# Dense attention: the mask by an identity matmul and plain maxima; the rows with the maxima by two transfers inside SBUF

## The chip, the cores and the metric

The kernel runs on one core of a Trainium2 chip. The core has five engines that take their instructions in order, each from its own queue: TensorE (PE, with the loads of its stationary operands as PEld), VectorE (DVE), ScalarE (ACT), GpSimd (POOL) and SyncE (SP, which here only issues transfers). They wait for each other on semaphores. The metric is the device time of one execution in microseconds (us), the median of several runs.

## The reference, cut to what matters

Two layers over 8 batches of 256 tokens with 256 features. Each layer is an attention over a context and a mixture of experts. The change is in the two attentions.

```python
def _L0_xattn_ref(q, k, v, mask, ...):          # dense, 16 heads of 16 features
    score = einsum('bhnd,bhmd->bhnm', qh, kh)
    score = where(mask, -1e9, score)             # the mask: one for all heads of a batch
    attn = softmax(score, axis=-1)
    x = einsum('bhnm,bhmd->bhnd', attn, vh)
    return x @ Wo.T + bo
def _L1_xattn_ref(query, key, value, ...):       # sparse: softmax within each 64x64 block
    scores = einsum('bhpqd,bhpkd->bhpqk', qg, kg) * scale
    attn = softmax(scores, axis=-1); ob = einsum(..., attn, vg)
    out = segment_sum(ob, rows)                  # blocks of one row of blocks are added
    return out @ Wo.T
x = x + _L0_xattn_ref(layernorm(x), ctx, ctx, mask, ...)
x = x + _L0_ffn_ref(layernorm(x), ...)
x = x + _L1_xattn_ref(layernorm(x), ctx, ctx, ...)
x = x + _L1_ffn_ref(layernorm(x), ...)
```

## The kernel before

The program is five phases, each closed by a barrier of all engines: `setup` (weights turned, masks prepared), the dense attention (`attention` with `layer` 0), the first mixture, the sparse attention (`attention` with `layer` 1), the second mixture. Nothing of one phase overlaps the next, so what a phase loses or gains goes into the whole.

An attention computes each head's scores twice. The first scores (`scores_q`, L892, matmul L901) have the queries on the partitions; DVE takes each row's maximum from them (`maximum`, L706). The second scores (`scores_k`, L912, matmul L921) have the keys on the partitions, so that their exponentials can be the moving operand of the next matmul. For these the maximum has to stand in the contraction: three bf16 parts of each query and key lie stacked in six groups of 16 rows of `qs` and `ks`, and below them rows with minus the maximum, as a high and a low bf16 part, against rows of ones (`marks`). So from the maxima to the second scores there is a chain: PE turns them (`max_turn`, L905), DVE splits them into `mp[:, 0]` and `mp[:, 1]` (`max_parts`, L724), SP moves them into the rows of `qs` (`max_rows`, L410), and PE's first `scores_k` of the batch waits on `m_rows` (L915). Before the change SP writes `mp` to a DRAM tensor `maxima` (one transfer in the dense layer, four in the sparse one, L416), waits until they have landed, and reads them back with one transfer (L418).

The work is software pipelined by batch. In step i PE goes through the 16 heads of batch i with `scores_k`, and between them runs `scores_q` for batch i+1, and the turning and the projections (`turn_x`, `turn_c`, `queries`, `keys`, `values`) for batch i+2, in a fixed order that `steps` (L348), `number` and the constants at L335 to L343 give. In the dense layer heads 0 to 3 of the first scores come first in a step, then head 0 of the second ones, `turn_x`, `turn_c`, heads 4 and 5 of the first scores, and so on. The scores have two PSUM banks, so head n+2 of the first scores waits for the maximum of head n (L899). ACT takes the exponentials (L629), POOL multiplies them by the mask in the dense layer (L463), PE multiplies by the values (`outputs`, L948), DVE divides (`normalise`, L740, L744).

The mask enters the dense first scores on DVE: one instruction for each of a head's two query tiles adds the batch's `floor` (0, or -2^30 where masked) and reduces to the maximum (L714). `floor_in` (L704) copies the batch's floor ahead of it at the start of a step, after `norm_tokens` (L664). `residual` (L753) adds the projected output to x (L758), then the bias `bo` (L761), then takes the statistics (L765).

SP's order in a step (L435) is: load the context of batch i+2, stack the second half of the heads of i+1, store the parts of i+2 to DRAM, stack their first half (twelve transfers each), then `max_rows` of i+1.

## Time and profile before

| what | us |
|---|---|
| median of 3 runs (lowest, highest) | 1068.37 (1068.27, 1069.14) |
| the profiled execution's own time | 1068.18 |
| its span | 1066.5 |
| setup | 0 to 37.5 |
| dense attention | 37.5 to 342.6 |
| first mixture | 342.6 to 542.6 |
| sparse attention | 542.6 to 826.8 |
| second mixture | 826.8 to 1066.5 |

Busy over the span: PE 818.8 us (77%), DVE 688.5 us (65%), ACT 445.7 us (42%), POOL 421.5 us (40%). These shares are means over five phases with different limits, so the stage tables count for more than they do. In a timeline row the first figure is the start, the second the length of the group, and the bracket the idle time of that engine ahead of it with what ended it. PEclk is the TensorE clock that was granted: 1.00 is 2.4 GHz, 0.50 is 1.2 GHz. The phases' ends are read from the first transfer or copy of the next one behind the barrier.

### The profile page before, as it was taken

The numbers are of one execution on the slowest core, as the hardware profiler recorded it, in microseconds if no ns is written. First come the engines' busy times: TensorE is split into PE (matmuls) and PEld (weight loads), VectorE is DVE, ScalarE is ACT, GpSimd is POOL, SyncE is SP. The second block draws the span as 40 slices with busy tenths as digits, with TensorE's granted clock in tenths as the row PEclk, the third lists the DMA queues.
The fourth block names the chain that finished last, engine by engine and source line by source line (L and its number), as shares of the span: only waits on it lengthen the run. The fifth ranks groups of instructions, "written<-read, shape, count | busy, mean of one in ns | idle before, by whom it ended". The sixth has DMA issues, their size and how long they took to land. (4 is left out here: it accounts for less than half of the span.)

```text
span 1066.5 us, 19891 instructions
## 1 busy us (share of the span) xinstructions
PE 818.8 (77%) x6138; PEld 612.7 (57%) x6139; DVE 688.5 (65%) x1862; ACT 445.7 (42%) x727; POOL 421.5 (40%) x407
## 2 busy tenths in 40 slices
PE   2657877877875769999635789989886729999964
PEld 1424544554442769999522556656544719999951
DVE  4477789888867622222254589879986665666648
ACT  4424333443442244444122556646653315555520
POOL 1005566656785022222121255535544014555520
PEclk9868899999998579999856899989998559999987
DMA  6054434334420211111215654434420311222244
GB/s 187 23 149 124 97 102 129 108 100 95 120 81 18 83 30 36 40 35 30 76 48 149 138 131 132 124 97 141 139 79 1 129 21 54 71 69 73 70 133 135
DMA packets 128491, 95.90 MB, mean 90 GB/s; under 512 B 16565, under 2 KB 121301, under 8 KB 128214
## 3 DMA queue, kind: packets, MB, share of 16 engines
q1 hardware_dynamic: 104518, 58.22, 20.7%
q10 hardware_dynamic: 18336, 21.56, 6.3%
q0 software_dynamic: 5568, 15.25, 4.7%
q8 instruction: 36, 0.59, 0.2%
q14 instruction: 33, 0.27, 0.1%
HBM read 67.66 MB, written 27.15 MB: 89 GB/s over the span
## 5 line engine op out<-in xcount | busy, mean ns | idle before, releaser
L629 ACT ACTIVATE a_pt<-ps 128x512 f32<-128x512 f32 x256 | 145.0, 598 | 213.9 <-PE ps L921 197.8
L463 POOL TENSOR_TENSOR a_pt<-a_pt,a_counts 128x512 int32<-128x512 int32 x128 | 166.7, 1328 | 125.6 <-ACT a_pt L629 125.1
L1540 PE MATMUL ps<-f_xsT,f_w 128*128 128x128 f32 x1232 | 150.7, 279 | 0.0
L901 PE MATMUL ps<-a_ks,a_qs 96*128 96x256 bf16 x512 | 100.8, 308 | 64.0 <-DVE a_m L714 42.8
L1540 PEld LDWEIGHTS ps<-f_xsT,f_w 128*128 128x128 f32 x1232 | 146.2, 196 | 0.1
L1570 PE MATMUL ps<-w,f_hT 128*128 x616 | 142.8, 380 | 2.1 <-DVE f_y L1399 1.3
L1194 POOL DMA_INDIRECT results<-f_y,f_target x58 | 58.9, 1016 | 161.6 <-DVE f_y L1401 104.1
L1372 DVE TENSOR_TENSOR f_hT<-ps,f_b 128x512 f32<-128x512 f32 (+1 forms) x58 | 50.2, 866 | 111.1 <-PE ps L1540 110.1
L1570 PEld LDWEIGHTS ps<-w,f_hT 128*128 128x128 f32 x616 | 112.6, 190 | 15.8 <-issue 2.9
L751 DVE RECIPROCAL a_sums<-a_sums 128x128 f32<-128x128 f32 x128 | 112.8, 918 | 7.0 <-ACT a_out L583 7.0
L921 PE MATMUL ps<-a_qs,a_ks 99*128 99x256 bf16 (+1 forms) x512 | 97.0, 284 | 25.9 <-DMA a_qs<-maxima 14.5
L722 DVE TENSOR_REDUCE a_m<-ps 128x8 f32<-128x512 f32 x128 | 81.2, 677 | 52.2 <-PE ps L901 51.1
L714 DVE CUSTOM_DVE_ANT_0 ps<-ps,a_floor 128x256 f32<-128x256 f32 x256 | 100.3, 451 | 17.5 <-issue 17.5
L901 PEld LDWEIGHTS ps<-a_ks,a_qs 96*128 96x128 bf16 x512 | 42.5, 104 | 118.4 <-DVE a_m L714 64.4
L1179 POOL DMA_INDIRECT f_xs<-normed,f_source x58 | 59.1, 1019 | 103.4 <-DVE f_source L1365 80.5
L1224 ACT COPY f_w<-w 128x1024 f32 (+1 forms) x58 | 76.7, 1325 | 26.7 <-issue 16.7
L1235 ACT ACTIVATE f_hT<-f_hT 128x512 f32<-128x512 f32 (+1 forms) x58 | 44.7, 770 | 88.6 <-DVE f_hT L1372 88.6
L921 PEld LDWEIGHTS ps<-a_qs,a_ks 99*128 99x128 bf16 (+1 forms) x512 | 45.9, 101 | 61.7 <-ACT a_pt L629 21.9
L948 PE MATMUL ps<-a_pt,a_vz 128*32 128x256 f32 x1024 | 71.6, 399 | 5.8 <-POOL a_pt L463 4.5
L948 PE MATMUL ps<-a_pt,den_ones 128*32 128x256 f32 x1024 | 69.7, 391 | 0.0
L471 POOL TENSOR_TENSOR a_sums<-a_sums,a_times 128x256 f32<-128x256 f32 x32 | 23.3, 728 | 102.2 <-DVE a_sums L751 102.0
L948 PEld LDWEIGHTS ps<-a_pt,den_ones 128*32 128x32 f32 x1024 | 34.5, 114 | 24.0 <-issue 3.4
(228 smaller groups left out, 1266.2 us busy)
## 6 DMA issues: line engine op xcount, KB each, us to landing
w<-in_L_ffn_W ACTq DMA_DIRECT2D x32, 512.0 KB, 4.4
parts<-a_parts SPq DMA_DIRECT2D x32, 384.0 KB, 3.1
a_qs<-parts SPq DMA_DIRECT2D x192, 64.0 KB, 2.8
a_ks<-parts SPq DMA_DIRECT2D x192, 64.0 KB, 2.7
a_ctx<-in_ctx SPq DMA_DIRECT2D x16, 256.0 KB, 3.1
normed<-f_xn SPq DMA_DIRECT2D x8, 512.0 KB, 3.0
x<-in_x ACTq DMA_DIRECT2D x1, 2048.0 KB, 17.4
w<-results SPq DMA_DIRECT2D x4, 512.0 KB, 6.0
```

The lines of the kernel that those rows point to most:

```text
L463: nc.gpsimd.tensor_tensor(bits, bits, counts[p][:, :], ALU.mult).then_inc(s["p"], 1)
L629: nc.scalar.activation(pt[:, n % PB, :], ps_st[:, n % 2, :], ACT.Exp).then_inc(s["p" if sparse else "exp"], 1)
L714: op = nc.vector.tensor_tensor_reduce(out=scores, in0=scores, scale=1.0, scalar=-2 * NEG, op0=ALU.add, op1=ALU.max, in1=floor[:, t, :], ac ...
L722: nc.vector.tensor_reduce(dst, src, AX.X, ALU.max).then_inc(s["max"], 1)
L751: nc.vector.reciprocal(quarter, quarter).then_inc(s["rec"], 1)
L901: op = nc.tensor.matmul(ps_s[:, n % 2, t * S:(t + 1) * S], qs[p][0:SROWS, head(n), t * P:(t + 1) * P], ks[p][0:SROWS, head(n), :], start=T ...
L921: op = nc.tensor.matmul(ps_st[:, n % 2, t * S:(t + 1) * S], ks[p][0:KROWS, head(n), t * P:(t + 1) * P], qs[p][0:KROWS, head(n), :], start= ...
L948: op = nc.tensor.matmul(out, lhs, rhs, start=start, stop=stop, tile_position=(0, 32 * g), skip_group_check=not sparse)
L1179: nc.gpsimd.indirect_dma_start(out=xs[q][:, :], out_offset=None, in_=xn_dram[:, :], in_offset=bass.IndirectOffsetOnAxis(ap=source[:, j:j + ...
L1224: nc.scalar.copy(w1[p][:, :], c.w1[:, bass.ds(e * (KT * F), KT * F)]).then_inc(s["w1"], 1)
L1540: op = nc.tensor.matmul(ps_h[p][:, f * P:(f + 1) * P], w1[p][:, k * F + f * P:k * F + (f + 1) * P], xsT[p][:, k, :], start=k == 0, stop=k ...
L1570: op = nc.tensor.matmul(ps_y, hT[p][:, f, :], c.w2[:, bass.ds(e * (FT * D) + f * D, D)], start=f == 0, stop=f == FT - 1)
```

## The change

In the dense layer the floor is added by PE: behind each of a head's two first score matmuls comes a second one into the same PSUM region, with a bf16 identity as the stationary and the batch's floor as the moving operand, its address formed from the batch's number. DVE then takes both maxima with one plain reduction, as in the sparse layer; `floor_in` is gone, with the copy that it made. The bias `bo` is split in setup into three bf16 parts on three partitions, and enters the output projection as one more matmul for each query tile; DVE's addition of it is gone. In both layers SP moves `mp` straight into the rows of `qs`, in two transfers per batch, the high part as soon as it is there and the low part behind it; the rows of the sparse layer therefore stand in another order (part first, then block), and `marks` is built for that order.

```diff
@@ setup
+            sp.wait_ge(s["bo_step"], 5)
+            sp.dma_start(c.bo3[:, :], bo_part[:, :, :]).then_inc(s["bo_out"], 16)
             sp.wait_ge(s["unseen"], 1)
             sp.dma_start(c.unseen_dram.rearrange("(o b) k -> o (b k)", o=1), unseen[:, :]).then_inc(s["unseen_out"], 16)
             sp.wait_ge(s["unseen_out"], 16)
             sp.wait_ge(s["bias"], 6 * 16)
+            sp.wait_ge(s["bo_out"], 16)
...
+            dve.wait_ge(s["bias"], 6 * 16)
+            bo, rest = c.bo[0:1, :], bo_rest[:, :]
+            nc.vector.tensor_copy(bo_part[:, 0, :], bo).then_inc(s["bo_step"], 1)
+            dve.wait_ge(s["bo_step"], 1)
+            nc.vector.tensor_tensor(rest, bo, bo_part[:, 0, :], ALU.subtract).then_inc(s["bo_step"], 1)
...
+            nc.vector.tensor_copy(bo_part[:, 2, :], rest).then_inc(s["bo_step"], 1)
             dve.wait_ge(s["wt"], 8)
@@ attention
             def max_rows(b, p):
-                ready, left, sent = counts(b + 1, 16 * b, 16 * NC * (b + 1))
-                sp.wait_ge(s["m_parts"], ready)
-                if later(b):
-                    sp.wait_ge(s["m_rows"], left)
-                for n in range(NC):
-                    sp.dma_start(c.max_dram[n].rearrange("a h q -> h a q"), mp[n * H:(n + 1) * H, :, :]).then_inc(s["m_sent"], 16)
-                sp.wait_ge(s["m_sent"], sent)
-                sp.dma_start(qs[p][SROWS:FALL, :, :], c.max_dram[0:NC].rearrange("n a h q -> (n a) h q")).then_inc(s["m_rows"], 16)
+                step, ready, read = counts(b + 1, b + 1, H * (b - 1))
+                if later(b, 2):
+                    sp.wait_ge(s["st_ps"], read)
+                for a, (split, at) in enumerate((("m_step", step), ("m_parts", ready))):
+                    row = SROWS + a * NC
+                    sp.wait_ge(s[split], at)
+                    sp.dma_start(qs[p][row:row + NC, :, :], mp[0:NC * H, a, :]).then_inc(s["m_rows"], 16)
...
-            def floor_in(b):
-                if later(b):
-                    dve.wait_ge(s["max"], H * b)
-                nc.vector.tensor_copy(floor[:, :, :], c.floor[:, bass.ds(QT * b, QT), :]).then_inc(s["floor"], 1)
...
             def maximum(b, n):
-                if not sparse:
-                    if n == 0:
-                        dve.wait_ge(s["floor"], b + 1)
-                    dve.wait_ge(s["s_ps"], H * b + n + 1)
-                    nc.vector.memset(tick[:, n:n + 1], 0.0)
-                    for t in range(QT):
-                        scores = ps_s[:, n % 2, t * S:(t + 1) * S]
-                        op = nc.vector.tensor_tensor_reduce(out=scores, in0=scores, scale=1.0, scalar=-2 * NEG, op0=ALU.add, op1=ALU.max,
-                                                            in1=floor[:, t, :],
-                                                            accum_out=m[:, t, head(n):head(n) + 1])
-                    op.then_inc(s["max"], 1)
-                    return
                 dve.wait_ge(s["s_ps"], H * b + n + 1)
...
             def max_parts(b):
                 dve.wait_ge(s["mT_ps"], b + 1)
                 if later(b):
-                    dve.wait_ge(s["m_sent"], 16 * NC * b)
+                    dve.wait_ge(s["m_rows"], 32 * b)
...
             def residual(b):
                 nc.vector.tensor_tensor(x, x, y, ALU.add).then_inc(s["y"], 1)
-                if not sparse:
-                    dve.wait_ge(s["y"], b + 1)
-                    nc.vector.tensor_tensor(x, x, c.bo[:, :].unsqueeze(1).broadcast_to([P, QT, D]), ALU.add).then_inc(s["x_new"], 1)
...
             def scores_q(b, p, n):
                 for t in range(QT):
                     op = nc.tensor.matmul(ps_s[:, n % 2, t * S:(t + 1) * S], qs[p][0:SROWS, head(n), t * P:(t + 1) * P],
-                                          ks[p][0:SROWS, head(n), :], start=True, stop=True)
+                                          ks[p][0:SROWS, head(n), :], start=True, stop=sparse)
+                    if not sparse:
+                        op = nc.tensor.matmul(ps_s[:, n % 2, t * S:(t + 1) * S], c.identb[:, :],
+                                              c.floor[:, bass.ds(QT * b + t, 1), :].rearrange("p o k -> p (o k)"), start=False, stop=True)
...
             def scores_k(b, p, n):
-                    pe.wait_ge(s["m_rows"], 16 * (b + 1))
+                    pe.wait_ge(s["m_rows"], 32 * (b + 1))
...
             def project_out(b, p, t, qf_count):
+                if not sparse:
+                    op = nc.tensor.matmul(M0[:, t * D:(t + 1) * D], c.ones[0:3, :], c.bo3[:, :], start=False, stop=True)
...
@@ end of attention's PE block
+            for t in range(0 if sparse else QT):
+                op = nc.tensor.matmul((M0, M1)[t][:, 0:D], c.ones[0:3, :], c.bo3[:, :], start=False, stop=True)
```

PE, dense layer, at the head of the loop over steps, before: heads 0 to 3 of the first scores (L901), head 0 of the second (L921), then `turn_x`. Two rows are one head.

```order
L901 MATMUL ps<-a_ks,a_qs 128x256 [waits a0_max]
L901 MATMUL ps<-a_ks,a_qs 128x256
L899 REGISTER_ALU
L901 MATMUL ps<-a_ks,a_qs 128x256 [waits a0_max]
L901 MATMUL ps<-a_ks,a_qs 128x256
L917 ISA [waits a0_m_rows]
L919 ISA [waits a0_fall0]
L921 MATMUL ps<-a_qs,a_ks 128x256 [waits a0_exp]
L921 MATMUL ps<-a_qs,a_ks 128x256
L854 ISA
L849 MATMUL ps<-ident,a_xn 128x128 [waits a0_m_parts,set_wt]
```

The same place in the changed kernel, the last of the four heads and what follows it (L891 and L894 are the first scores and the floor, L914 the second scores, L839 `turn_x`).

```order
L889 REGISTER_ALU
L891 MATMUL ps<-a_ks,a_qs 128x256 [waits a0_max]
L894 MATMUL ps<-floor,identb 128x256
L891 MATMUL ps<-a_ks,a_qs 128x256
L894 MATMUL ps<-floor,identb 128x256
L908 REGISTER_ALU
L910 ISA [waits a0_m_rows]
L912 ISA [waits a0_fall0]
L914 MATMUL ps<-a_qs,a_ks 128x256 [waits a0_exp]
L914 MATMUL ps<-a_qs,a_ks 128x256
L844 ISA
L839 MATMUL ps<-ident,a_xn 128x128 [waits a0_m_parts,set_dup]
```

Each head has four matmuls where it had two, and nothing else stands between the heads; the order of the pieces is the old one. The waits and their places are the same.

DVE, dense layer, at the head of the same loop, before: `norm_tokens` (L664), the copy of the floor (L704), and the maximum of the first head (L711, L714), which is two adding reductions with an accumulator read behind each.

```order
L664 TENSOR_SCALAR a_xn<-x,mv,a_rstd 128x256
L703 ISA
L704 ISA [waits a0_max]
L704 COPY a_floor<-floor 128x512
L710 REGISTER_ALU [waits a0_floor,a0_mT_ps]
L711 MEMSET a_tick 1x1 [waits a0_s_ps]
L714 ISA ps,a_m<-ps,a_floor 128x256
L714 ISA a_m 128x1
L714 ISA ps,a_m<-ps,a_floor 128x256
L714 ISA a_m 128x1
```

The same place in the changed kernel (L679 is `norm_tokens`, L719 the reduction).

```order
L679 TENSOR_SCALAR a_xn<-x,mv,a_rstd 128x256
L796 REGISTER_ALU
L716 ISA [waits a0_mT_ps]
L719 TENSOR_REDUCE a_m<-ps 128x2 [waits a0_s_ps]
L716 REGISTER_ALU
L719 TENSOR_REDUCE a_m<-ps 128x2 [waits a0_s_ps]
```

The copy is gone, and a head is one instruction instead of five.

SP, sparse layer, first batch, before: the last stack of the keys (L407), the writes of the maxima (L416), the read (L418), and the next context (L386).

```order
L407 DMA a_ks<-parts 16x8x256 x5
L416 DMA maxima<-a_mp 16x2x256 [waits a0_m_parts]
L416 DMA maxima<-a_mp 16x2x256 x3
L418 DMA a_qs<-maxima 8x4096 [waits a0_m_sent]
L386 DMA a_ctx<-in_ctx 128x2x256 [waits set_mask]
```

SP, the same place of the changed kernel (L422 the stack, L433 the rows with the maxima, L401 the context). Semaphores are reused from phase to phase, so a name in brackets can be that of an earlier phase.

```order
L422 DMA a_ks<-parts 16x8x256 x5
L433 DMA a_qs<-a_mp 4x16x256 [waits a0_m_step]
L433 DMA a_qs<-a_mp 4x16x256 [waits a0_m_parts]
L401 DMA a_ctx<-in_ctx 128x2x256 [waits set_bias]
```

Five transfers with a wait for landing in between have become two without one; the context of the next batch stands directly behind them.

## Rows read from the trace of the kernel before

**Rows 1.** Stages: us, busy (count) of PE, PEld, DVE, ACT, POOL; PEclk, DMA, GB/s

```profile
64.90:80.00 15.10, 10.12 (x34) 2.38 (x34) 13.59 (x83) 0.00 (x0) 0.00 (x0) 0.50 0.50 139
148.00:182.00 34.00, 26.46 (x234) 16.94 (x234) 29.67 (x104) 13.90 (x25) 21.04 (x17) 0.95 0.41 111
```

**Rows 2.** The same view, around the start of one dense step, 2 or 4 us

```profile
151.00:153.00 2.00, 1.22 (x6) 0.76 (x7) 2.00 (x14) 0.00 (x0) 0.00 (x0) 0.75 0.57 158
153.00:155.00 2.00, 2.00 (x11) 1.88 (x11) 0.69 (x4) 1.18 (x2) 0.99 (x1) 0.50 0.50 145
155.00:157.00 2.00, 2.00 (x12) 1.61 (x11) 1.61 (x10) 1.67 (x3) 0.68 (x2) 0.90 0.07 20
...
161.00:165.00 4.00, 3.23 (x21) 2.53 (x20) 3.97 (x16) 1.44 (x3) 1.60 (x2) 1.00 0.31 100
```

**Rows 3.** Groups of DVE, dense stage: busy us, mean ns, idle before

```profile
L714 DVE CUSTOM_DVE_ANT_0 ps<-ps,a_floor 128x256 f32<-128x256 f32 x256 | 100.3, 451 | 17.5 <-issue 17.5
...
L744 DVE TENSOR_TENSOR a_oT<-ps,a_rec 128x256 f32<-128x256 f32 x16 | 6.8, 424 | 0.5
```

**Rows 4.** Group of DVE, sparse stage

```profile
L722 DVE TENSOR_REDUCE a_m<-ps 128x8 f32<-128x512 f32 x128 | 81.2, 677 | 52.2 <-PE ps L901 51.1
```

**Rows 5.** Single lines: duration ns shortest, median, longest; first and last start

```profile
L704 DVE COPY a_floor<-floor x8: 274/1348/1349, 62.6 to 282.5; 128x512 bf16<-128x512 bf16 x4, 128x512 bf16 x4
...
L761 DVE TENSOR_TENSOR x<-x,bo x8: 692/1095/10511, 141.6 to 340.1; 128x512 f32<-128x512 f32 x4, 128x512 f32 x4
```

**Rows 6.** Groups of PE, dense stage first, sparse stage second

```profile
L901 PE MATMUL ps<-a_ks,a_qs 96*128 96x256 bf16 x256 | 52.1, 313 | 47.9 <-DVE a_m L714 42.8 <-DMA a_ks<-parts 3.9 <-issue 1.1
...
L921 PE MATMUL ps<-a_qs,a_ks 104*128 104x256 bf16 x256 | 47.6, 280 | 18.8 <-DMA a_qs<-maxima 13.8 <-ACT a_pt L629 4.8
```

**Rows 7.** Timeline of one dense step

```profile
148.85 1.35 DVE L704 COPY a_floor<-floor 128x512 bf16 x1
...
151.41 0.39 PE L901 MATMUL ps<-a_ks,a_qs 96*128 96x256 bf16 x2 [3.60 <-DVE a_m L714]
...
160.40 0.61 PE L901 MATMUL ps<-a_ks,a_qs 96*128 96x256 bf16 x4
...
178.31 1.74 DVE L740 RECIPROCAL a_rec<-ps 128x256 f32<-128x256 f32 x1
...
180.43 2.57 DVE L664 TENSOR_SCALAR a_xn<-x,mv,a_rstd 128x256 f32 x2
```

**Rows 8.** Timeline of PE: the floor in setup; matmuls with computed addresses

```profile
29.52 1.92 PE L256 MATMUL ps<-floor,ones 128*128 128x256 bf16 x16
...
443.57 3.62 PE L1570 MATMUL ps<-w,f_hT 128*128 x16
```

**Rows 9.** Timeline of the end of setup

```profile
33.46 0.32 SPq L134 DMA_DIRECT2D unseen_keys<-unseen  x1
...
33.78 1.22 DVE L224 COPY woT<-ps 128x1024 f32<-128x1024 f32 x1 [0.59 <-PE ps L267]
34.65 1.87 ACT L180 CAST kept<-ps 128x2048 bf16<-128x2048 f32 x1 [1.22 <-PE ps L275]
```

**Rows 10.** Timeline of the sparse stage, where steps begin

```profile
590.78 0.61 PE L921 MATMUL ps<-a_qs,a_ks 104*128 104x256 bf16 x2 [2.74 <-DMA a_qs<-maxima]
...
613.34 1.81 SPq L416 DMA_DIRECT2D maxima<-a_mp  x4
...
616.10 1.04 DVE L664 TENSOR_SCALAR a_xn<-x,mv,a_rstd 128x256 f32<-128x256 f32 x2
...
618.88 0.39 PE L921 MATMUL ps<-a_qs,a_ks 104*128 104x256 bf16 x2 [2.87 <-DMA a_qs<-maxima]
...
790.89 0.61 PE L921 MATMUL ps<-a_qs,a_ks 104*128 104x256 bf16 x4 [1.26 <-DMA a_qs<-maxima]
```

**Rows 11.** Transfers: count, size of one, median us from issue to landing

```profile
maxima<-a_mp SPq DMA_DIRECT2D x40, 16.0 KB, 1.8
...
a_ks<-unseen_keys ACTq DMA_DIRECT2D x8, 8.0 KB, 2.6
```

More of the change, by code:

```diff
@@ L116, in setup @@
         row = st.enter_context(nc.sbuf_tensor("row", [P, 1], I32))
-        s = sems(nc, "set", "raw ident identb one dup wt_ps wt bias x mask cst odd ones every keep keepdiag floor floorT_ps allowed masks_ps unseen unseen_out kept_ps kept stat")
+        s = sems(nc, "set", "bo_step bo_out raw ident identb one dup wt_ps wt bias x mask cst odd ones every keep keepdiag floor floorT_ps allowed masks_ps unseen unseen_out kept_ps kept stat")
         block = st.enter_context(nc.Block())
@@ L323, in attention @@
             fall = mp[32:33, 0, :]
[L324 to L325 removed]
+            names += " counts"
         s = sems(nc, f"a{layer}", names)
@@ L803, in _ @@
                 if has_max:
-                    if not sparse:
-                        floor_in(i + 1)
                     dve.wait_ge(s["mT_ps"], i + 1)
```

32 lines of the change are left out of this document (18 added, 14 removed).

## The prediction, made before the changed kernel was run

> **What bounds the kernel now.** I read the stages first, since the five phases are walled off by barriers. Three of them are touched: setup, the dense and the sparse attention. A full dense step lasts 34.0 us with DVE busy for 29.67 and PE for 26.46 [rows 1], so DVE is near its limit and PE is not far off. Next came the groups: PE's largest idle time in the dense stage, 42.8 us, is ahead of the first scores and ends with a maximum on DVE [rows 6]. The timeline shows where most of it sits: at the start of each step PE waits 3.60 us for the first maximum, behind the two instructions of norm_tokens and the copy of the floor [rows 7]. The same place viewed by the clock: after that pause the granted clock is 0.75, 0.50 and 0.90 in three successive 2 us windows, while PE is 100% busy in two of them [rows 2]. So the pause is paid twice, as idle time and as 1.7 us of full-clock work lost in the 6 us behind it (0.25 x 2 + 0.50 x 2 + 0.10 x 2). In the sparse stage PE waits 13.8 us for the rows with the maxima [rows 6], once at each of the eight steps' beginnings: 2.74 us at the first, 2.87 at the second, 1.26 at the last [rows 10].
>
> **The change part by part.** I sum against the profiled execution's own time, 1068.18 us; it is 0.2 below the median of 1068.37, so the forecast needs no shift.
>
> *Setup.* The last copy of DVE ends at 35.00 (33.78 + 1.22) [rows 9]. Behind it come five operations on one partition, each waiting for the one before. A two-input operation of 256 columns takes 0.42 us [rows 3]; I take that for all five as an upper bound and 1.8 us as the value, so the parts stand at 36.8. SP then issues the transfer of the parts, and its in-order queue holds the unseen keys behind it, which before were sent at 33.46 [rows 9]. Two issues at 0.3 us and a landing of 1.8 to 2.6 us [rows 11] give 39.2 to 40.0. What ended the phase before was the ACT copy at 36.52 (34.65 + 1.87) [rows 9]; POOL, PE and ACT all wait at the barrier. Cost: +2.7 to +3.5, nothing hides it; I take +2.7, since the small write of 1.8 us is the nearer row.
>
> *The first batch's 16 heads* run before the loop, with PE at granted clock 0.50 for all of 15.1 us and DVE busy for 13.59 [rows 1]. A head cost DVE 0.78 us (100.3 us over 128 heads) [rows 3] and costs 0.63 as a plain reduction (81.2 over 128) [rows 4]; some 0.80 with its waits before. Four matmuls take PE's place as the limit. A floor matmul of 256 columns costs at most 0.12 us at full clock (16 in 1.92) [rows 8]; I take 0.11, and 0.22 at half. With two banks, two heads need a reduction, four matmuls, the array's delay of some 0.17 us (0.39 for two matmuls of 0.11) and two handovers of 0.05: 1.4 us at full clock, 1.85 at half. That is 0.70 or 0.93 a head against 0.80: -1.6 to +2.1 in all.
>
> Which one depends on whether PE at some 90% busy (1.7 of 1.85) is granted the higher clock: in the row at 0.50 it was busy for 67% (10.12 of 15.10) [rows 1], in a window at 1.00 for 81% (3.23 of 4.00) [rows 2]. The Trainium skill (TensorE: Matmul & The Clock Gate, Part 1: The HAM clock gate) says that the slow clock is the default and that activity releases it; by that the stretch would end with a gain of some 1 us. The 67% row speaks against counting on it, since the work there is as regular. I take +0.5 for the stretch.
>
> *A full dense step (five of them, steps 1 to 5).* First stretch, from the end of norm_tokens at 148.9 to the eighth head of the first scores at 160.40, 11.5 us [rows 7]: PE sets the pace here. The copy of the floor goes with its handover, -1.5 (it takes 1.35 us, against 0.27 at its shortest [rows 5]). The pause falls from 3.6 to some 1.1 to 1.5 us; I take it to leave the clock at 1.00, as the 0.77 us of idle time in the window from 161 to 165 did [rows 2], so -1.7. The first reduction is 0.2 shorter. Six heads bring two floor matmuls each: 12 x 0.11 = +1.3. Sum -2.1.
> Second stretch, from 160.40 to the end of the next norm_tokens at 183.0, 22.6 us [rows 7]: DVE sets it. The addition of bo, 1.10 us in the median [rows 5], goes: -1.2 with its handover. Eight maxima save 0.15 each, -1.2. Against that stand +0.2 for the eighth head's floor matmuls and +0.3 for head 15, whose scores wait for a maximum and now take longer; and a new wait: the second-last division (at 178.31 [rows 7]) needs the outputs that PE now finishes later relative to DVE, which I put at +0.8. Sum -1.1.
> Together -3.2; I take -2.6, since DVE's instructions get longer in some places, by 0.27 to 1.35 for the copy and 0.69 to 10.5 for the addition [rows 5], which I lay to POOL working beside them, and where they do shifts with the order in time. Five steps: -13.0. The bounds are -3.2 a step and +0.9. The upper one is a floor matmul at 0.23 us, from the nearest row with addresses computed on the queue, 16 in 3.62 [rows 8], which has twice the array work: 32 x 0.11 more is +3.5. The addition of bo on PE is two matmuls a step, 0.2 us beside DVE's work.
>
> *Step 0 and step 6* lack part of the work, and DVE is less loaded; I take -1.5 each (0 to -2.6). *Step 7* has no maxima. At its end the last addition of bo (0.69 us [rows 5]) goes and two matmuls come: -0.4.
>
> *The sparse steps.* Before, the four writes issued from 613.34, the wait for their landing and the read ended at 618.88, 5.5 us later [rows 10]. Now two issues of some 0.45 us (1.81 for four) and one landing of 1.8 to 2.6 [rows 11] give 2.7 to 3.5 us, so the rows stand 2 to 2.8 us sooner, and the transfer of the high part can start before the low part exists. The next that is late is norm_tokens on DVE: at this step it ends at 617.14 (616.10 + 1.04) [rows 10], and turn_x, behind the second scores' head 0, needs it. So 1.74 of 2.87 us is gained here. At that ratio of 0.61 the eight steps yield 8.4 of the 13.8; with all of it, 13.8. I take -10.5. The context's transfer, which stood behind the read in SP's queue, also leaves some 2 us sooner, so it is no new wait. The first batch's rows in the dense stage arrive sooner too, at no gain, as PE is then still at the first scores.
>
> The transfers' landing is the one price not shown. The nearest rows are 16 KB writes to DRAM at 1.8 and 8 KB to one partition at 2.6 [rows 11]. The Trainium skill (DMA: Bandwidth & Descriptors, "Why a DMA increments its semaphore by 16 and not by 1") says that such a transfer uses as many engines, up to 16, as divide the slowest dimension of both sides; for 64 partitions onto 4 that is 4 engines, and by it the landing would be nearer 2.6, which costs this sum nothing, as the rows would still arrive by 617.
>
> The sum: 2.7 + 0.5 - 13.0 - 3.0 - 0.4 - 10.5 = -23.7; 1068.2 - 23.7 = 1044.5.
>
> **The rivals.** *PE takes DVE's place in the dense stage.* For it: PE gets 32 x 0.11 = 3.5 us a step on 26.46, and the floor's address is computed, whose issue no row shows at 0.11. Against it: the 1.7 us that the clock gives back. Then the dense stage yields nothing, and with setup, the start at +2 and the sparse gain it is 1068.2 + 2.7 + 2 - 10.5 - 4 (bo and half of the two partial steps) = 1058.
>
> *The sparse wait is only handed on.* If norm_tokens, the stacked keys or a late landing keep PE waiting, 4 us remain of the 10.5: 1051. That is also how it goes if the direct transfers land as late as the way through DRAM.
>
> *Slower.* Floor matmuls at over 0.23 us each, because of computed addresses or because PE stays at 0.50 more often. All 256 of them are on PE, which would set the pace everywhere. From 0.11 + 23.7 / 256 = 0.20 us on, the gain is eaten; at 0.23 it is 1068.2 - 23.7 + 256 x 0.12 = 1075. Against it: L1570's row has an address computed for every second matmul and keeps 0.23 for twice the array work [rows 8], so its issue is at most that.
>
> *More than forecast.* If the first heads run at full clock, the steps give 3.2 and the sparse wait goes entirely: -1.6 + 2.7 - 16 - 4 - 0.4 - 13.8 = -33, 1035.
>
> **How the numbers follow.** Forecast (1038 to 1049): 0.53. Sparse wait handed on (1049 to 1053): 0.13. PE in DVE's place (1053 to 1062): 0.17. More (below 1038): 0.08. Slower: 0.06. Within 0.2%, about what a measurement of this kernel can tell from no change: 0.03. The range runs from 1033 to 1059, which leaves out most of the slower case, the no-change case, and a part of the third, under 2 in 10. Faster by over 0.2%: 0.53 + 0.13 + 0.17 + 0.08 = 0.91.
>
> **What would show it.** Right: PE's idle time ahead of the first scores falls from 42.8 us to under 20, the granted clock of a dense step goes from 0.95 to 1.00, steps of 31 to 32 us, setup ending near 40, and the idle time on the rows with the maxima under 4 us in the sparse stage. Wrong: floor matmuls over 0.15 us apart at clock 1.00, DVE waiting on PE for the maxima, a clock of 0.50 through the first 16 heads with over 0.9 us a head, or second scores that wait as long as before, for the rows or for turn_x. The forecast falls if the dense stage is not shorter by at least 8 us.

## The result and the profile after

| | before | after |
|---|---|---|
| median us (lowest to highest) | 1068.69 (1068.27 to 1069.14), 4 runs | 1042.64 (1040.58 to 1046.26), 4 runs |
| profiled execution, us | 1068.18 | 1043.9 |
| setup | 37.52 | 41.06 |
| dense attention | 305.13 | 290.06 |
| first mixture | 199.97 | 200.16 |
| sparse attention | 284.19 | 272.59 |
| second mixture | 239.69 | 238.23 |

After to before is 0.9761, with a 95% interval of 0.9730 to 0.9792. The forecast was 1044.5, with a range of 1033 to 1059. By phases it was +2.7 for setup, -15.9 for the dense stage and -10.5 for the sparse one; the two profiles show +3.5, -15.1 and -11.6.

One warning first. Executions of one program differ by some us, and the profiles show where: in the 14 profiled executions of this study the second mixture, which nothing touches, took 237.9 to 241.1 us. The sparse stage took 267.8 to 276.1 in the nine executions with the direct transfers (filler, which adds work there, not counted). So the last 1.5 us of the table (239.69 to 238.23) are no effect of the change, and a difference of 2 us in one stage of one pair is not either.

Stages of the changed kernel: us, busy (count) of PE, PEld, DVE, ACT, POOL, then PEclk, DMA share, GB/s. The first row answers to the first of [rows 1], the second to the second; the last three are the start of that step, and answer to [rows 2].

```profile
67.20:82.30 15.10, 11.14 (x66) 5.61 (x66) 12.32 (x21) 1.07 (x1) 0.00 (x0) 0.89 0.52 144
177.90:210.80 32.90, 30.07 (x293) 19.49 (x285) 26.60 (x40) 13.70 (x25) 22.38 (x19) 1.00 0.40 115
...
211.00:213.00 2.00, 1.43 (x12) 0.80 (x10) 1.95 (x3) 0.00 (x0) 1.88 (x2) 1.00 0.45 121
213.00:215.00 2.00, 2.00 (x18) 1.76 (x18) 1.29 (x2) 1.03 (x3) 0.35 (x1) 1.00 0.84 194
215.00:217.00 2.00, 2.00 (x15) 1.78 (x13) 1.29 (x2) 1.56 (x4) 1.26 (x2) 1.00 0.70 142
```

A dense step is now PE's: busy for 30.07 of 32.90 us, where DVE is busy for 26.60; before it was DVE with 29.67 of 34.00. The clock stays at 1.00 through the start of the step, where it was 0.75, 0.50 and 0.90. The floor matmuls, here with a computed address, stand 0.11 us behind their neighbours (PE's timeline):

```profile
211.24 0.27 PE L891 MATMUL ps<-a_ks,a_qs 96*128 96x256 bf16 x1
211.35 0.27 PE L894 MATMUL ps<-floor,identb 128*128 x1
211.46 0.27 PE L891 MATMUL ps<-a_ks,a_qs 96*128 96x256 bf16 x1
```

The dense stage as a whole, before and after:

```profile
37.52:342.65 305.13, 226.50 (x1872) 136.71 (x1872) 238.87 (x845) 113.65 (x203) 169.21 (x132) 0.89 0.37 98
41.06:331.12 290.06, 247.65 (x2144) 157.30 (x2144) 196.38 (x317) 112.63 (x203) 166.26 (x132) 0.94 0.40 103
```

PE has 272 more matmuls and is busy 21.2 us longer, but idle 36.2 us less (42.4 for 78.6), and DVE is busy 42.5 us less.

Groups of the dense stage of the changed kernel: operation, count, busy us and mean ns, then the idle time before it and what ended it. They answer to [rows 3, 6].

```profile
L891 PE MATMUL ps<-a_ks,a_qs 96*128 96x256 bf16 x256 | 65.6, 285 | 16.8 <-DVE a_m L719 10.0 <-issue 2.9 <-DMA a_ks<-parts 2.6
L894 PE MATMUL ps<-floor,identb 128*128 128x256 bf16 (+1 forms) x256 | 65.2, 284 | 0.0
...
L719 DVE TENSOR_REDUCE a_m<-ps 128x2 f32<-128x512 f32 x128 | 83.6, 686 | 29.6 <-PE ps L894 27.0
L737 DVE RECIPROCAL a_rec<-ps 128x256 f32<-128x256 f32 x16 | 28.1, 1754 | 24.4 <-PE ps L941 24.4
```

PE's idle time ahead of the first scores has gone from 47.9 to 16.8 us, the part that ends with a maximum from 42.8 to 10.0. The floor matmuls come without a wait. The waiting is DVE's now: 27.0 us for scores with the floor in them, and 24.4 us for the outputs that the division needs.

The second scores of the sparse stage in the changed kernel, then the stage as a whole, before and after:

```profile
L914 PE MATMUL ps<-a_qs,a_ks 104*128 104x256 bf16 x256 | 47.4, 279 | 8.8 <-ACT a_pt L644 5.1 <-DMA a_qs<-a_mp 3.5
...
542.62:826.81 284.19, 229.60 (x1936) 148.84 (x1936) 214.10 (x350) 151.25 (x275) 126.58 (x134) 0.89 0.41 108
531.28:803.87 272.59, 226.18 (x1936) 146.54 (x1936) 213.75 (x350) 150.96 (x275) 126.46 (x134) 0.91 0.42 111
```

The wait for the rows has fallen from the 13.8 us of [rows 6] to 3.5. The granted clock of the stage is 0.91; before it was 0.89, with PE busy for 229.60 us for the same 1936 matmuls.

### The profile page after: what moved, and what is told of

Read it like the earlier page. It is cut to its first block and busy times, and to the rows that moved or that the text cites. A ratio compares the mean times of both kernels' runs of the same rounds, so it can differ in the third digit from the quotient of the medians.

```text
span 1042.1 us, 19888 instructions
## 1 busy us (share of the span) xinstructions
PE 835.8 (80%) x6410; PEld 630.2 (60%) x6411; DVE 647.5 (62%) x1339; ACT 444.5 (43%) x727; POOL 418.4 (40%) x407
## 5 line engine op out<-in xcount | busy, mean ns | idle before, releaser
L478 POOL TENSOR_TENSOR a_pt<-a_pt,a_counts 128x512 int32<-128x512 int32 x128 | 163.8, 1305 | 113.8 <-ACT a_pt L644 113.2
L719 DVE TENSOR_REDUCE a_m<-ps 128x2 f32<-128x512 f32 (+1 forms) x256 | 164.7, 680 | 71.7 <-PE ps L891 40.8
L891 PE MATMUL ps<-a_ks,a_qs 96*128 96x256 bf16 x512 | 113.1, 290 | 34.4 <-DVE a_m L719 18.9
L914 PE MATMUL ps<-a_qs,a_ks 99*128 99x256 bf16 (+1 forms) x512 | 95.7, 279 | 15.1 <-ACT a_pt L644 10.4
L891 PEld LDWEIGHTS ps<-a_ks,a_qs 96*128 96x128 bf16 x512 | 46.7, 101 | 84.3 <-DVE a_m L719 49.2
L914 PEld LDWEIGHTS ps<-a_qs,a_ks 99*128 99x128 bf16 (+1 forms) x512 | 44.9, 99 | 49.8 <-ACT a_pt L644 22.5
L894 PE MATMUL ps<-floor,identb 128*128 128x256 bf16 (+1 forms) x256 | 65.2, 284 | 0.0
L941 PEld LDWEIGHTS ps<-a_pt,den_ones 128*32 128x32 f32 x1024 | 34.4, 113 | 23.4 <-issue 2.4
```

Source lines behind the costliest of these rows:

```text
L478: nc.gpsimd.tensor_tensor(bits, bits, counts[p][:, :], ALU.mult).then_inc(s["p"], 1)
L719: nc.vector.tensor_reduce(dst, src, AX.X, ALU.max).then_inc(s["max"], 1)
L891: op = nc.tensor.matmul(ps_s[:, n % 2, t * S:(t + 1) * S], qs[p][0:SROWS, head(n), t * P:(t + 1) * P], ks[p][0:SROWS, head(n), :], start=T ...
L894: op = nc.tensor.matmul(ps_s[:, n % 2, t * S:(t + 1) * S], c.identb[:, :], c.floor[:, bass.ds(QT * b + t, 1), :].rearrange("p o k -> p (o ...
L914: op = nc.tensor.matmul(ps_st[:, n % 2, t * S:(t + 1) * S], ks[p][0:KROWS, head(n), t * P:(t + 1) * P], qs[p][0:KROWS, head(n), :], start= ...
L941: op = nc.tensor.matmul(out, lhs, rhs, start=start, stop=stop, tile_position=(0, 32 * g), skip_group_check=not sparse)
```

## The experiments

Theory: the dense stage gains because DVE is relieved and the pause at the start of each step goes, the sparse stage because of the direct transfers; setup pays. Rivals: the transfers also act in the dense stage, the floor matmuls cost as much as DVE gains, the bias is what counts, the setup is late for another reason. Phases are read from each run's profile, in us.

| run | setup | dense | sparse | ratio to before (95%) |
|---|---|---|---|---|
| direct_only | 37.8 | 305.7 | 272.6 | 0.990 (0.9872 to 0.9928) |
| by_dram | 40.5 | 294.7 | 288.9 | 0.9967 (0.9945 to 0.9989) |
| by_dram_2 | 40.3 | 292.4 | 287.6 | 0.995 (0.992 to 0.998) |
| bo_on_dve | 38.2 | 290.2 | 270.4 | 0.9798 (0.976 to 0.9836) |
| bo_early | 37.5 | 288.3 | 272.2 | 0.9748 (0.9712 to 0.9784) |
| no_floor | 40.2 | 282.1 | 267.8 | 0.9717 (0.9666 to 0.9768) |
| floor_copy | 40.6 | 300.1 | 276.1 | 0.9918 (0.9894 to 0.9942) |
| old_maximum | 40.5 | 314.3 | 270.5 | 1.0017 (0.999 to 1.0044) |
| before_again | 37.8 | 304.4 | 281.6 | one execution, 1064.05 us |
| after_again | 41.1 | 290.4 | 271.3 | 0.9781 (0.9741 to 0.9821) |
| bo_early_again | 38.5 | 289.4 | 274.1 | 0.976 (0.9722 to 0.9798) |
| filler | 37.2 | 291.1 | 273.0 | 0.9763 (0.9724 to 0.9802) |

### The transfers by themselves: direct_only, by_dram, by_dram_2, before_again

direct_only gives the kernel before the new `max_rows` with its marks and waits. by_dram is the complement, the changed kernel with the old ones (the waits and the marks, left out here, go back too):

```diff
 def max_rows(b, p):
-    for a, (split, at) in enumerate((("m_step", step), ("m_parts", ready))):
-        ...
-        sp.dma_start(qs[p][row:row + NC, :, :], mp[0:NC * H, a, :]).then_inc(s["m_rows"], 16)
+    for n in range(NC):
+        sp.dma_start(c.max_dram[n].rearrange("a h q -> h a q"), mp[n * H:(n + 1) * H, :, :]).then_inc(s["m_sent"], 16)
+    sp.wait_ge(s["m_sent"], sent)
+    sp.dma_start(qs[p][SROWS:FALL, :, :], c.max_dram[0:NC].rearrange("n a h q -> (n a) h q")).then_inc(s["m_rows"], 16)
```

> The kernel before with the direct transfers alone (both layers); mask, maxima and bias stay on DVE as they were. Theory (the parts add up, and the direct transfers act in the sparse stage alone): setup 37.5 us, dense stage 305 +- 1 us as before, since PE comes to the second scores there only after four heads of the first ones; sparse stage 272.6 us as in the changed kernel (before: 284.2); 1068.4 - 11.6 = 1057, between 1055.5 and 1058.5. Rival (part of the dense gain is the rows' earlier arrival): the dense stage falls by 3 us or more too, 1053.5 or less.

> The changed kernel with the rows of the maxima sent through DRAM again in both layers; mask by PE and plain maxima stay. Theory: the dense stage keeps its 290 us, the sparse stage goes back to 284 us; 1042.6 + 11.6 = 1054, between 1052.5 and 1056. Rival (the dense stage, with its slack gone, now needs the short way): the second scores of each dense step wait for the rows by 1 to 2 us, dense stage 298 to 304 us, 1062 to 1068.

direct_only went as the theory said: 1056.72 us, dense stage 305.65 as before, sparse stage 272.59. by_dram went by neither: 1063.76, some 10 us over the theory. Its dense stage is 4.6 us longer than the changed kernel's, but without any wait of the second scores for the rows, so the rival's mechanism is not there. And its sparse stage, with the same instructions as before the change, took 4.7 us longer than there. Two more runs bear on that:

> As by_dram, but with the DRAM tensor of the maxima declared at its old place, behind that of the unseen keys. by_dram's sparse stage took 288.9 us where the kernel before, with the same instructions there, took 284.2. Theory (where the tensor lies in DRAM sets how long the way through it takes): sparse stage 284 +- 1 us, dense stage 290 to 292 us, 1054. Rival (the way through DRAM varies by itself, or the stage's transfers got slower otherwise): sparse stage 287 us or more again, dense stage 294 us, 1063.

> The kernel before, profiled once more. Its sparse stage took 284.2 us in the first profile, but 288.9 and 287.6 in two kernels whose sparse stage has the same instructions. Theory (the stage varies by some us from execution to execution, the rows' way through DRAM lasts about 287): sparse stage 285 to 290 us, dense stage 305 +- 1.5. Rival (the two other kernels made the stage slower, by where things lie): 284 +- 0.7 us.

The place of the DRAM tensor is not the cause (by_dram_2: 287.63), and the kernel before did not move up in a second profile (281.63). Neither theory holds: with the way through DRAM the stage took some 283 us in the old kernel and 288 in the changed one, in two executions each. The traces show where a part of that arises: the rows' first write stands behind the stack of the keys in SP's queue. Summed over the eight steps it was issued 3.8 and 2.7 us after the low part was there in the old kernel, and some 5.4 us after it in both by_dram and by_dram_2; and in the last step the read started 4.2 us after the first write for 2.8. What makes the stack end later is left open. What holds is that no execution with DRAM (281.6 to 288.9) came near one with direct transfers (267.8 to 276.1). The same row for by_dram_2, with the stage behind it:

```profile
L914 PE MATMUL ps<-a_qs,a_ks 104*128 104x256 bf16 x256 | 48.2, 283 | 20.4 <-DMA a_qs<-maxima 15.8 <-ACT a_pt L644 4.4
...
533.19:820.82 287.63, 231.16 (x1936) 149.96 (x1936) 214.22 (x350) 151.39 (x275) 126.42 (x134) 0.89 0.41 107
```

Beside the changed kernel that is 12.3 us more of wait for the rows, and 5.0 us more of PE being busy with the same matmuls, at a clock of 0.89 for 0.91: the wait is paid twice here too.

So the direct transfers were worth nothing in the dense stage of the old kernel (direct_only), and 2.0 to 4.6 us in that of the changed one (292.42 and 294.67 against 290.06 and 290.37; three executions with the early split, which have the same dense stage, took 288.3 to 291.1, so the lower end is hardly clear of the spread). PE's waits in the dense stage of by_dram name what it was (us in total, times, longest):

```profile
PE ps L839 <- DMA a_ctx<-in_ctx: 3.1, 3, 1.3
```

This wait is 1.4 us in by_dram_2, and it is absent in the kernel before, in direct_only and in the changed kernel. By DRAM SP stands between the write of the maxima and the read (2.9 us in one step of the kernel before, from 144.53 to 147.43; 1.4 to 3.6 us over the steps), and the next batch's context is queued behind the read. In steps of 34 us it still came in time, in shorter ones it does not. The clock behind such a pause would be the rest of the 2.0 to 4.6; that part is not shown.

### The floor: old_maximum, floor_copy, no_floor

Three runs take the dense gain apart. floor_copy puts the copy of the floor back on DVE, into a buffer that nobody reads (the space of `bo`, which is free by then, so that its row reads bo<-floor). old_maximum has the adding reductions back as well, so that the floor is added twice. no_floor takes the floor matmuls away:

```diff
 floor_copy:  for i, p, has_max, has_prep in steps(dve): ...
+    if not sparse: floor_in(i + 1)
 old_maximum: the same, and in maximum(b, n)
+    op = nc.vector.tensor_tensor_reduce(out=scores, in0=scores, ..., in1=floor[:, t, :], accum_out=...)
 no_floor:    def scores_q(b, p, n): ...
-    op = nc.tensor.matmul(ps_s[:, n % 2, t * S:(t + 1) * S], c.identb[:, :], c.floor[...], start=False, stop=True)
```

> The changed kernel with the old copy of the floor on DVE put back at its place ahead of each batch's first maximum; nothing reads the copy. Theory (the pause at the start of a step is paid in full, and once more in the clock behind it): pause from 0.8 back to over 2 us, granted clock of a dense step below 1.00 again, +1.5 to +2.5 us a step, dense stage 300 to 307 us, 1053 to 1060. Rival (DVE has slack now, the copy falls into waits it has anyway): dense stage 290 to 294 us, 1043 to 1047, granted clock 1.00.

> The changed kernel with the copy of the floor and the two adding reductions of each head back on DVE, while PE keeps its floor matmuls: the floor is added twice. So PE's price without DVE's relief. Theory (PE's added matmuls lengthen the first stretch of a step by 1.3 us, DVE's work sets the rest as before; bo stays off DVE, -1.2): a step as long as before, 34.0 to 34.5 us, dense stage 303 to 309 us, 1055 to 1061. Rival (the floor matmuls are hidden beside DVE's reductions altogether): a step of 32.8 us, dense stage 296 us, 1048.

> The changed kernel without the 256 floor matmuls; the first maxima are then taken over masked keys too (the mask itself still enters behind the exponentials). Theory (PE has become the limit of a dense step, 30.1 us busy of 32.9): each step gets shorter by 2 to 3.5 us, the 32 matmuls' own time, dense stage 268 to 277 us instead of 290, 1019 to 1030. Rival (DVE still sets the second stretch of a step, the floor matmuls cost only where PE leads, 12 x 0.11 us): -1.3 us a step, dense stage 279 to 283 us, 1032 to 1036.

Measured: floor_copy 1058.57 us, old_maximum 1069.75, no_floor 1036.09. They make a ladder of the dense stage: before 305.1; with the floor on PE and no relief of DVE (and the bias on PE and direct rows) 314.3; with plain reductions 300.1; without the copy 290.1; without the floor matmuls 282.1. So PE's work alone costs 9.2 us, the plain reductions give back 14.2 and the missing copy 10.0.

These are stages of one profiled execution each, and the times of the whole kernel share the gain out otherwise. By the ratios of the table, times 1068 us, the plain reductions give 10.6 us, the missing copy 14.6 (against after_again) or 16.8 (against the first measurement), and the floor matmuls cost 6.8 or 4.7. The profiled executions lie 3.6 us (old_maximum), 1.8 us (floor_copy) and 5.0 us (no_floor, 1031.09) under their medians, and the sparse stage, with the same instructions in all three, took 270.5, 276.1 and 267.8 us in them. So the signs of the three steps are shown; their sizes are known to some 4 to 7 us.

floor_copy decided for its theory, at its lower end, and shows both halves of the price. PE in one of its steps, with DVE beside it (timeline: start, length; in brackets the idle time before), and then the clock of three windows:

```profile
214.93 0.28 PE L901 MATMUL ps<-a_ks,a_qs 96*128 96x256 bf16 x1 [0.45 <-DMA a_ks<-parts]
217.86 0.28 PE L901 MATMUL ps<-a_ks,a_qs 96*128 96x256 bf16 x1 [1.85 <-DVE a_m L726]
```

```profile
213.71 2.23 DVE L680 TENSOR_SCALAR a_xn<-x,mv,a_rstd 128x256 f32 x2 [0.41 <-issue]
215.86 1.35 DVE L720 COPY bo<-floor 128x512 bf16 x1
217.13 2.08 DVE L726 TENSOR_REDUCE a_m<-ps 128x2 f32<-128x512 f32 x3
```

```profile
216.00:218.00 2.00, 0.15 (x3) 0.13 (x3) 2.00 (x3) 0.00 (x0) 1.05 (x1) 1.00 0.78 221
218.00:220.00 2.00, 2.00 (x12) 1.40 (x11) 1.56 (x3) 0.00 (x0) 0.00 (x0) 0.61 0.56 152
220.00:222.00 2.00, 2.00 (x12) 1.79 (x11) 0.22 (x1) 1.45 (x3) 1.27 (x1) 0.54 0.50 146
```

The copy stands between norm_tokens and the first maximum, PE pauses 1.85 us, and the two windows after it are at 0.61 and 0.54. In the changed kernel the pause at that place is 0.57 us, and the clock stays at 1.00. Not every step pays: of the seven intervals between the rows' transfers four are 2.7 to 2.8 us longer than in the changed kernel, the others within 0.5 us of it.

old_maximum fell above its theory's range (314.3 for 303 to 309). The likely reason, which no run takes apart, is that with two banks a head's matmuls and its reduction stand one behind the other, so that PE's longer head and DVE's long reduction add up: PE waits 25.8 us for maxima in this row, 10.0 in the changed kernel.

```profile
L914 PE MATMUL ps<-a_ks,a_qs 96*128 96x256 bf16 x256 | 71.6, 305 | 30.6 <-DVE a_m L731 25.8 <-DMA a_ks<-parts 2.5
```

no_floor decided for its rival: the 28 us of added matmuls (256 x 0.11) cost 8.0. Its row for the first scores shows DVE's part of the idle time back at 18.4 us, from 10.0, and behind it stands its dense stage:

```profile
L891 PE MATMUL ps<-a_ks,a_qs 96*128 96x256 bf16 x256 | 50.3, 306 | 28.2 <-DVE a_m L719 18.4 <-DMA a_ks<-parts 4.7 <-issue 3.7
...
40.21:322.31 282.10, 227.43 (x1888) 135.09 (x1888) 194.23 (x317) 113.16 (x203) 167.09 (x132) 0.90 0.40 106
```

Two things pay for the other 20 us. With the floor matmuls PE is idle 12.3 us less (42.4 for 54.7): DVE is close behind, and PE would have waited anyway. And PE is busy only 20.2 us longer and not 28, since the granted clock of the stage is 0.94 with them and 0.90 without, which makes the other matmuls shorter.

### The bias: bo_on_dve, bo_early, and the two again

bo_on_dve leaves `bo` where it was, on DVE, with no split and no bias matmuls. bo_early keeps the change, and moves the five operations of the split ahead of the sixth turned weight, where DVE waited 2.37 us for PE:

```diff
 for n in range(8):
     l, w = divmod(n, 4)
+    if n == 5:
+        dve.wait_ge(s["bias"], 6 * 16)
+        ... the five operations that stood behind the loop
     dve.wait_ge(s["wt_ps"], n + 1)
```

> The changed kernel with the bias bo added by DVE as before: no split in setup, no transfer of the parts, no bias matmuls. Theory (DVE still sets part of the pace, and the setup's addition is what delays the barrier): setup 37.5 to 38.5 us instead of 41.1 (-3), dense stage longer by 0.6 us in each of 8 steps (+5): 1044.5, between 1041 and 1048. Rival (DVE is no longer the limit in any stretch, the addition is covered by the waits it now has): dense stage 290 us, 1039.5. Second rival (the drift of 1.04 us ahead of the split came from the new code too): setup at 37.5 exactly.

> The changed kernel with the five operations that split bo moved forward on DVE, into its wait of 2.4 us for PE ahead of the sixth turned weight; the transfer of the parts so leaves before the unseen keys exist. Theory (the setup's price is the chain split, issue of 0.90 us, issue, landing, at the end of the queues): setup 38 to 38.5 us, -2.7, and nothing else moves: 1040, between 1038 and 1041.5. Rival (the barrier is late for another reason, the turned weights or the last copy on ACT): setup at 40.5 or more, 1042.6.

> The changed kernel once more, beside the two that follow. Setup 40 to 41 us, dense stage 290 +- 2, sparse stage 268 to 276 (seven executions with direct transfers so far), ratio 0.973 to 0.979.

> bo_early once more, on the same chip as the changed kernel. Theory (the early split takes the setup's price away): setup 37.5 to 38.5 us, 2.5 to 3.5 us under the changed kernel beside it, ratio 0.0025 to 0.0035 lower. Rival (the phases behind take it back or it was a good draw): within 1 us of the changed kernel.

bo_on_dve: setup 38.16 and a dense stage of 290.16, as in the changed kernel (290.06, 290.37). By that stage it is the first rival's row: taking the bias off DVE gains little that shows. Why is in DVE's groups of that run:

```profile
L723 DVE RECIPROCAL a_rec<-ps 128x256 f32<-128x256 f32 x16 | 27.9, 1745 | 16.8 <-PE ps L931 16.8
...
L744 DVE TENSOR_TENSOR x<-x,bo 128x512 f32<-128x512 f32 (+1 forms) x8 | 9.8, 1222 | 0.3
```

The additions take 9.8 us, and the wait of the division for PE's outputs is 7.6 us shorter than in the changed kernel (16.8 for 24.4). DVE waits there for most of that anyway. But this is one execution, and at 1039.51 us the fastest of four. Their median is 1044.05 us (1039.51 to 1046.72); it lies where the theory put it, 1.4 and 4.9 us above the two medians of bo_early, whose setup is as short. And the five intervals between the second and the seventh transfer of the rows, where the dense steps are full, add up to 160.0 us here, and to 157.3 to 159.1 in the five executions of the changed kernel and the early split: some 0.3 us a step. So the bias on PE is worth some 0.3 us a step by the profiles, and between nothing and some 5 us by the times; the runs do not decide it.

What the move to PE costs in setup is seen in the changed kernel's timeline (SP's transfers, then the first and last operation of the split), with the first transfer behind the barrier as the end of the phase. It answers to [rows 9]:

```profile
37.78 0.90 SPq L136 DMA_DIRECT2D bo<-bo_part  x1
38.73 0.37 SPq L138 DMA_DIRECT2D unseen_keys<-unseen  x1
41.06 0.92 SPq L401 DMA_DIRECT2D a_ctx<-in_ctx  x2
```

```profile
35.96 0.27 DVE L233 CAST bo_part<-bo 1x256 bf16<-1x256 f32 x1
...
37.47 0.28 DVE L241 CAST bo_part<-bo_rest 1x256 bf16<-1x256 f32 x1
```

In bo_early_again the issue is as long, but over before the keys exist:

```profile
32.28 0.90 SPq L136 DMA_DIRECT2D bo<-bo_part  x1
34.37 0.28 SPq L138 DMA_DIRECT2D unseen_keys<-unseen  x1
38.45 0.92 SPq L402 DMA_DIRECT2D a_ctx<-in_ctx  x2
```

Seven executions with the late split have a setup of 40.2 to 41.1 us, three with the early one 37.2 to 38.5, four without any 37.5 to 38.2. So setup's price is this chain, and the early split takes it away. In the time as a whole it shows less: bo_early 1039.16 (1038.08 to 1040.60); in the direct comparison bo_early_again 1042.65 (1042.39 to 1043.04) and after_again 1044.09 (1042.98 to 1047.58), 1.4 us apart, with overlapping intervals of the ratio. The sparse stage of bo_early_again happened to take 2.7 us more than that of after_again. bo_early is the best version here that computes the whole; that its gain over the changed kernel is above 1 us is shown for the setup phase, not for the sum.

### The clock in the sparse stage: filler

```diff
 def scores_k(b, p, n):
     if n == 0:
+        if sparse:
+            if later(b): pe.wait_ge(s["p"], H * b - 1)
+            for _ in range(24):
+                nc.tensor.matmul(ps_st[:, 0, 0:P], c.ones[:, :], c.identb[:, :], start=True, stop=True)
         pe.wait_ge(s["m_rows"], 32 * (b + 1))
```

> bo_early, and in the sparse stage 24 matmuls of 128 columns with a result that nobody reads, ahead of each step's wait for the rows with the maxima. Theory (part of the sparse stage's price for a wait is the clock behind it: 0.50 for some 4 us behind a pause of 1.87 us): PE stays busy over the pause, no step of the stage falls to 0.50 there, mean granted clock 0.93 or more (0.91 to 0.92 with direct transfers so far), PE busy for real work some 2 to 5 us less, stage 266 to 270 us; 2 to 4 us under bo_early. Rival (the clock falls for other waits, and 8 x 1.3 us of matmuls is added to steps where the rows are already there): stage 272 to 280 us, 0 to 8 us over bo_early.

The groups of PE, and the stage:

```profile
L920 PE MATMUL ps<-a_qs,a_ks 104*128 104x256 bf16 x256 | 46.4, 274 | 5.4 <-ACT a_pt L645 4.8 <-DMA a_qs<-a_mp 0.4
L913 PE MATMUL ps<-identb,ones 128*128 128x128 bf16 x192 | 13.3, 231 | 0.0
...
528.24:801.23 272.99, 230.41 (x2128) 156.25 (x2128) 213.70 (x350) 150.48 (x275) 126.50 (x134) 0.93 0.41 111
```

Both halves came true at once. The clock rose to 0.93 (bo_early: 0.90 and 0.91) and the wait fell to 0.4 us; PE was busy 3.5 us longer than in bo_early_again (230.41 for 226.90), though it did some 12 us of filling (24 matmuls in 2.6 us in the first step, at half clock, and in 1.3 us in each of seven others), so the real work took some 7 to 8 us less than in the two executions of bo_early. But the filling also runs in the steps whose rows are already there, and the stage took 273.0 us, in the rival's range and between the 272.2 and 274.1 of bo_early. So the clock behind the waits is a real part of the stage's price; this way of buying it back costs what it brings.

## Why the prediction was right, and where it was not

*Setup: the mechanism right, one term too small.* The split took 1.79 us as forecast (35.96 to 37.75), and the unseen keys queued behind the transfer as said. Its issue took 0.90 us, not 0.3. The first pair shows +3.5, but 1.04 us of it is there before the split begins (DVE's last weight copy starts at 34.82 instead of 33.78); over all runs the late split costs 2.8 (40.6 on average, against 37.8 without any).

*The first 16 heads: +0.5 forecast, a wrong choice between two readings.* The clock was 0.89, not 0.50, and the reductions took 12.0 us (67.90 to 79.87) for 12.8. The Trainium skill (TensorE: Matmul & The Clock Gate, Part 1: The HAM clock gate) says that the slow clock is the default and that activity releases it; the 0.89 agrees. The gain is gone a little later: PE then stood idle for 2.93 us (1.10 before) ahead of its next scores, at 83.24. The first second scores came 45.7 us after setup, for 46.0 before.

*The dense steps: -2.6 forecast for each of five, -2.4 measured.* The transfers of the rows with the maxima start at these times, one pair a step:

```profile
81.05 1.17 SPq L433 DMA_DIRECT2D a_qs<-a_mp  x2
111.80 1.16 SPq L433 DMA_DIRECT2D a_qs<-a_mp  x2
145.38 1.14 SPq L433 DMA_DIRECT2D a_qs<-a_mp  x2
176.57 1.14 SPq L433 DMA_DIRECT2D a_qs<-a_mp  x2
208.91 1.18 SPq L433 DMA_DIRECT2D a_qs<-a_mp  x2
239.00 1.16 SPq L433 DMA_DIRECT2D a_qs<-a_mp  x2
270.17 1.14 SPq L433 DMA_DIRECT2D a_qs<-a_mp  x2
294.45 1.14 SPq L433 DMA_DIRECT2D a_qs<-a_mp  x2
```

The intervals are 30.7, 33.6, 31.2, 32.3, 30.1, 31.2 and 24.3 us; before they were 30.0, 34.4, 34.2, 34.4, 33.6, 34.0 and 26.3. The second to the sixth sum to -12.2 (forecast -13.0), what lies before them to -1.9 (forecast 0.5 - 1.5), what lies behind to -1.0 (forecast -1.9). The sum is near, its terms are not, so its closeness is in part luck (and that the direct rows bring the dense stage nothing was true of the old kernel only, as far as by_dram and by_dram_2 show). By the stages of the profiles:
- The bias on PE, forecast at -1.2 a step, was worth some 0.3 (bo_on_dve). That DVE would be made to wait for the outputs was in the forecast, at +0.8; what it missed is that this wait would cover most of the addition.
- The copy and its pause, forecast at -3.2 a step, were worth 10.0 us over the stage (floor_copy): 2.7 to 2.8 us in four steps, where it is paid as idle time and in the clock as said, and next to nothing in the others. By the ratios it is more, 14.6 to 16.8.
- The plain reductions, forecast at -1.4 a step, were worth 14.2 us, 1.8 a batch (old_maximum against floor_copy); by the ratios 10.6.
- The floor matmuls, forecast at +1.8 a step with those of the second stretch, cost 8.0 us, 1.0 a batch (no_floor), by the ratios 4.7 to 6.8. Their price was 0.11 us each at full clock with a computed address, as taken from [rows 8]; what the forecast left out is that without them the stage's clock falls from 0.94 to 0.90, so that a part of their time comes back in the other matmuls.

The rival that PE takes DVE's place was half true: PE is now the busier engine of a step, and the step is 2.4 us shorter all the same.

*The sparse steps: -10.5 forecast, -11.6 in the first pair, -10.9 over two pairs (282.9 to 272.0), with errors that cancel.* One step of the changed kernel (PE's timeline, DVE's low part of the maxima with SP's transfers, and the windows behind them; compare the second step in [rows 10]):

```profile
603.99 0.39 PE L914 MATMUL ps<-a_qs,a_ks 104*128 104x256 bf16 x2 [1.87 <-DMA a_qs<-a_mp]
605.35 1.11 PE L839 MATMUL ps<-ident,a_ctx 128*128 128x128 f32 x4 [0.53 <-DMA a_ctx<-in_ctx]
```

```profile
598.42 0.42 DVE L728 SCALAR_TENSOR_TENSOR a_mp<-ps,a_mp 64x256 bf16<-64x256 f32 x1
```

```profile
595.55 3.68 SPq L422 DMA_DIRECT2D a_ks<-parts  x6
599.27 1.17 SPq L433 DMA_DIRECT2D a_qs<-a_mp  x2
```

```profile
605.00:607.00 2.00, 1.65 (x8) 1.40 (x9) 0.21 (x2) 0.99 (x3) 0.09 (x1) 0.50 0.78 134
607.00:609.00 2.00, 2.00 (x8) 1.61 (x7) 2.00 (x3) 0.69 (x2) 0.00 (x0) 0.50 0.58 106
```

The landing was mis-sized. The rows are there 4.7 us after the first issue in this step, 4.2 to 4.7 in the four steps where PE waited for them, where 2.7 to 3.5 was forecast: two issues take 1.17 us, not 0.9, and the landing 3.0 to 3.6 us behind them, not 1.8 to 2.6. The Trainium skill (DMA: Bandwidth & Descriptors, "Why a DMA increments its semaphore by 16 and not by 1") has such a transfer run on 4 engines; the measured 3.0 to 3.6 lies beyond the side to which that rule pointed. By DRAM it was 5.4 to 6.0, so the rows came 0.8 to 1.8 us sooner, step against step, not 2 to 2.8. Nor did the high part leave ahead of the low one in these steps: both were there at 598.84, but SP's in-order queue was still issuing the stack of the keys. In five of the eight steps the pair stood behind that stack, 0.4 to 1.0 us after both parts were there (0.7 to 1.2 in after_again); in the other three the high part left first, and PE did not wait. But norm_tokens did not take the rest back: turn_x waited for it 2.1 us longer over the whole stage (24.9 us against 22.8, most of it at the stage's start; 23.6 against 23.0 in the second pair), where the forecast let it eat 39% of the gain. Nearly all of the shorter way was gained, since PE waited in all eight steps before. The clock, which the forecast counted in the dense stage only, also acts here: in this step 1.87 us of pause and a second one of 0.53 are followed by two windows at 0.50.

*The signs named ahead.* The idle time with a maximum at its end fell to 10.0 us (under 20 was named), the clock of a dense step to 1.00 as named, the five full steps took 31.7 us on average (31 to 32 was named; singly 30.1 to 33.6), setup ended at 41 (near 40), the rows cost PE 3.5 us in the sparse stage (under 4), but 4.8 in after_again. Of the signs against the forecast one appeared: DVE waits on PE for the maxima's scores, 27.0 us in 26 waits, where the profile before names 2.8 us (and 17.5 us of idle time ahead of the reductions without a cause). The forecast had it stand for PE taking over the pace; the step got shorter all the same. The others did not appear: floor matmuls stand 0.11 us apart.

*What stays open:* why the way through DRAM costs 5 us more in the changed kernel's sparse stage than in the old one's. Part of it is a longer wait for the rows (15.8 and 16.3 us against 12.9 and 13.8), and the rows are later because the stack of the keys ahead of them in SP's queue ends later and because the last step's read starts later; what delays these two was not found. Open too is what the bias on PE is worth, between nothing and some 5 us.

## What to carry to other kernels

Work that moves from a loaded engine to one with room pays only where the loaded engine sets the pace: taking the bias addition away, which fell for the most part into a wait, brought some 0.3 us a step in the profiles, while a copy of about the same length at the start of a step cost 2.7 us in four steps of seven. A pause of TensorE is to be priced with the clock behind it, in every stage where the profile shows pauses, not only in the one that is being changed; and work added to it can be cheaper than its own length, where it fills pauses and the clock is higher for it. And an operation that is needed once belongs where its engine waits anyway: the split of the bias cost 2.8 us behind the last copy and nothing that shows ahead of a wait of 2.4 us.

## What the runs showed of the hardware

- A transfer inside SBUF is not cheap to issue: 0.56 us for 64 partitions onto 4, 0.90 us for one partition of 1.5 KB onto three, against 0.28 us for the read of 64 KB from DRAM into 8 partitions. It landed 3.0 to 3.6 us after the issue ended, where that read let PE go on after 2.3 us in the step shown in [rows 10] (616.27 + 0.28 to 618.88), and after 2.3 to 2.7 in all eight.
- A matmul of 256 bf16 columns whose moving operand has a computed address follows its neighbour by 0.11 us at full clock, as with a fixed one.
- A pause of 0.57 us left the clock at 1.00; one of 1.85 us was followed by 2 us windows at 0.61 and 0.54, and one of 1.87 us with a second of 0.53 by 4 us at 0.50.
- With 256 matmuls of 256 columns more in it, the dense stage had a granted clock of 0.94 for 0.90, and PE was busy 20.2 us longer for 28 us of added work.
